# The first two batches' routing moved into the second attention layer of a two-layer attention and mixture-of-experts kernel

**Trace summary.** The page is one execution under the profiler, slowest core; times in us unless marked ns, Lnnn a source line. Parts: engine busy times, 40 slices in busy tenths (PEclk is TensorE's granted clock), DMA queues, the critical chain, the costliest instruction groups (busy, mean ns, idle before and its releaser), DMA issues.

```text
span 660.5 us, 12786 instructions
## 1 busy us (share of the span) xinstructions
PE 503.5 (76%) x4820; PEld 398.5 (60%) x4820; DVE 434.4 (66%) x865; ACT 281.3 (43%) x563; POOL 211.9 (32%) x165
## 2 busy tenths in 40 slices
PE   0259788987443888999766797089999999999950
PEld 0237566765332666767545364078888888888830
DVE  3997999998568699999428802055666656656600
ACT  4335565656354455564352111034444444445420
POOL 2000000000000000000000777506777877788881
PEclk9988999999966899999995799579999999999995
DMA  8999900000000000000004332356987779779523
GB/s 303 267 239 230 241 6 2 2 2 1 1 0 1 2 1 2 2 2 1 2 1 160 113 113 108 121 179 197 212 230 195 191 208 208 201 187 213 115 24 67
DMA packets 56719, 71.87 MB, mean 109 GB/s; under 512 B 11778, under 2 KB 45037, under 8 KB 56545
## 3 DMA queue, kind: packets, MB, share of 16 engines
q1 hardware_dynamic: 40272, 57.35, 30.0%
q0 software_dynamic: 16400, 13.87, 11.6%
HBM read 42.09 MB, written 37.04 MB: 120 GB/s over the span
## 4 chain that ended last, share of the span: by engine, by line
PE 40%; DVE 28%; POOL 12%; issue 11%; ACT 4%; DMA 2%; POOLq 1%; SPq 0%; DVEq 0%; ACTq 0%
PE S L920 11%; DVE negmax L1138 9%; POOL xe_rows L358 6%; PE PJ L933 6%; PE S L699 3%; DVE both L1006 3%; DVE fwd L994 3%; PE PJ L649 3%; PE S L730 3%; PE TB L905 3%; POOL odd_out L369 3%; POOL out L369 3%; PE S L717 3%; PE PJ L692 2%; PE S L734 2%
## 5 line engine op out<-in xcount | busy, mean ns | idle before, releaser
L920 PE MATMUL S<-xgT,wgu_s 128*128 128x384 f32 x576 | 109.7, 343 | 1.4 <-DVE hidden_f L1411 1.4
L358 POOL DMA_INDIRECT xe_rows<-x_tok,slot_i x48 | 47.7, 994 | 194.9 <-ACT x_tok L588 180.6
L920 PEld LDWEIGHTS S<-xgT,wgu_s 128*128 128x128 f32 x576 | 100.4, 191 | 1.9 <-issue 1.9
L369 POOL DMA_INDIRECT out<-sig,y_token x48 | 79.4, 1653 | 45.5 <-ACT sig L623 30.1
L369 POOL DMA_INDIRECT odd_out<-sig,y_token x48 | 78.2, 1628 | 19.1 <-issue 16.1
L933 PE MATMUL PJ<-x8m,hidden_f 128*128 128x256 f32 (+1 forms) x256 | 72.0, 391 | 1.4 <-ACT sig L623 1.4
L1138 DVE TENSOR_REDUCE negmax<-S 128x4 f32<-128x512 f32 x64 | 58.2, 952 | 21.2 <-PE S L699 21.2
L447 ACT ACTIVATE prob<-S 128x1536 f32<-128x1536 f32 x32 | 46.5, 1452 | 52.2 <-PE S L699 51.6
L1406 DVE TENSOR_TENSOR hidden_f<-ek,S 128x384 f32<-128x384 f32 x32 | 17.7, 554 | 59.6 <-ACT ek L606 59.6
L730 PE MATMUL S<-q_sb,k_sb 32*128 32x128 f32 (+1 forms) x512 | 36.4, 354 | 24.7 <-DVE negmax L1138 24.7
L933 PEld LDWEIGHTS PJ<-x8m,hidden_f 128*128 128x128 f32 (+1 forms) x256 | 45.0, 187 | 15.7 <-issue 12.4
(11 more groups left out here) (182 smaller groups left out, 983.5 us busy)
## 6 DMA issues: line engine op xcount, KB each, us to landing
xe_rows<-x8m SPq DMA_DIRECT2D x4, 3468.0 KB, 38.7
ratio<-xe_rows SPq DMA_DIRECT2D x32, 433.5 KB, 4.2
ek<-in_wgu SPq DMA_DIRECT2D x32, 384.0 KB, 4.6
x8m<-in_wd SPq DMA_DIRECT2D x32, 256.0 KB, 3.1
x<-in_x SPq DMA_DIRECT2D x1, 1024.0 KB, 7.0
odd_out<-x8m SPq DMA_DIRECT2D x1, 1024.0 KB, 27.8
out<-side SPq DMA_DIRECT2D x8, 128.0 KB, 5.0
out<-odd_out POOLq DMA_DIRECT2D x1, 1024.0 KB, 8.0
```

The lines of the kernel that those rows point to most:

```text
L358: eng.indirect_dma_start(xe_rows, bass.IndirectOffsetOnAxis(slot_i[:, t, k:k + 1], 0), x_tok[:, t, :], None, bounds_check=ROWS - 1, oob_is ...
L369: eng.indirect_dma_start((out, odd_out)[j % 2], bass.IndirectOffsetOnAxis(y_token[:, j, t:t + 1], 0), ye_sb[:, j % 2, t, :], None, bounds_ ...
L920: ins = eng.matmul(S[:, m, 0:CAP], fast(wgu_s[:, j % 2, a, k, m * P:(m + 1) * P]), fast(xgT[:, j % 2, b, k, :]), start=n == 0, stop=n == N ...
```

**Timings so far.**

| what | value |
|---|---|
| median of three runs | 662.6 us |
| the profiled execution's own time | 662.36 us |
| its span | 660.5 us |
| PE / DVE / ACT / POOL busy | 76% / 66% / 43% / 32% of the span |
| chain that ended last, whole span | PE 40%, DVE 28%, POOL 12%, issue 11% |
| line L358 POOL (scatters of the rows) | x48, 47.7 us busy, 994 ns each |
| TensorE granted clock, 320 to 345 us | 0.99 |
| TensorE granted clock, 384 to 430 us | 0.81 |
| the residual of the last batch, DVE | starts at 345.36 us |
| first shared-expert product, PE | 367.38 us |
| experts' stretch, 430 to 640 us, PE busy | 204.04 of 210 us |

**Computes.**

```python
scores = jax.nn.softmax(x2d @ wg_router.T, axis=-1)
topk_w, topk_idx = jax.lax.top_k(scores, TOP_K)
topk_w = topk_w / (jnp.sum(topk_w, axis=-1, keepdims=True) + 1e-20)
flat_idx = topk_idx.reshape(-1)
oh = jax.nn.one_hot(flat_idx, E, dtype=jnp.int32)
pos_in_e = jnp.take_along_axis(jnp.cumsum(oh, axis=0) - 1, flat_idx[:, None], axis=1)[:, 0]
C = CAP_FACTOR * (T * TOP_K // E)
valid = pos_in_e < C
xe = jnp.zeros((E, C, D), x2d.dtype).at[flat_idx, safe_pos].add(x_rep)
# gate, up and down products of each expert over xe, gathered back and weighted
sh = jax.nn.silu(x2d @ ws_gate) * (x2d @ ws_up) @ ws_down
```

**Patch.** The routing is cut in pieces that are called inside the attention loop for batches 0 and 1, during batches 2 and 3 of the second attention layer, on TensorE, VectorE and ScalarE. Their router products, turned rows and places are put in bank `TB[:, 0]`, which the attention uses for the turned maxima, between two uses of it. Group 0 is placed inside batch 3 of the attention, group 1 behind its last value product. Batches 2 and 3 are routed after the attention as before, with the shared expert's input products put between their router products. `x_tok` lies over the weights of layer 0 now and `chosen` over `x8` and `y8`. GpSimd's program is unchanged: it scatters a tile when its rows, weights and slots are there. `choose` and `place_group` keep their instructions; the subtraction of the maximum is split off `choose`.

```diff
+        x_tok = sb("x_tok", [P, NT, RW])
...
-        wq = [sb_early(f"wq{l}", [P, NC, C]) for l in range(2)]
-        wk = [sb_early(f"wk{l}", [P, NC, C]) for l in range(2)]
-        wv = [sb_early(f"wv{l}", [P, NC, C]) for l in range(2)]
-        wo = [sb_early(f"wo{l}", [P, NC, C]) for l in range(2)]
+        w1 = [sb_early(f"{n}1", [P, NC, C]) for n in ("wq", "wk", "wv", "wo")]
...
-        chosen = over(prob, 0, NT, TOPK, E)
+        wq, wk, wv, wo = ((over(x_tok, i * NC * C, NC, C), w1[i]) for i in range(4))
...
-        SCORING, PLACING = 13, 6
+        SCORING, PLACING, EARLY = 13, 6, 2
+        def chosen_at(lo, hi):
+            half = (x8, y8)[lo // (NT // 2)][:, :, :].rearrange("p c t -> p (c t)").bitcast(F32)
+            first = lo - lo % (NT // 2)
+            return half[:, (lo - first) * TOPK * E:(hi - first) * TOPK * E].rearrange("p (t k e) -> p t k e", k=TOPK, e=E)
+        def logits_at(t):
+            return TB[:, 0, t % GT * E:(t % GT + 1) * E] if t < EARLY * GT else PJ[:, t * E:(t + 1) * E]
+        def rows_at(t):
+            return TB[:, 0, t % GT * C:(t % GT + 1) * C] if t < EARLY * GT else TB[:, t % 2, 0:C]
+        def places_at(lo, hi):
+            at, first = (TB[:, 0, :], lo - lo % GT) if lo < EARLY * GT else (OB, 0)
+            return at[:, (lo - first) * E:(hi - first) * E]
...
+            def score_exp(q):
+                tiles = slice(q * GT, (q + 1) * GT)
+                eng.wait_ge(sem("logit_made"), q + 1)
+                eng.activation(score[:, tiles, :], logit[:, tiles, :], ACT.Exp).then_inc(sem("score_exp"), 1)
+            def row_out(t):
+                eng.wait_ge(sem("x_tok_mm"), (t // GT + 1) * GT if t < EARLY * GT else t + 1)
+                eng.activation(x_tok[:, t, 0:C], rows_at(t), ACT.Copy).then_inc(sem("x_tok_made"), 1)
...
+                        if L and b >= B - 2 and u == 3:
+                            for t in range(GT):
+                                row_out((b - B + 2) * GT + t)
...
+                        if L and (b, u) in ((B - 3, 3), (B - 2, 3)):
+                            sigmoid_x(1, b - B + 3)
+                            eng.preload_act_table_set("natural_log_exp_and_others")
+                        if L and b >= B - 2 and u == 2:
+                            score_exp(b - B + 2)
...
-            for b in range(B):
+            for b in range(EARLY, B):
                 sigmoid_x(1, b)
-            for q in range(GROUPS):
-                tiles = slice(q * GT, (q + 1) * GT)
-                eng.wait_ge(sem("logit_made"), q + 1)
-                eng.activation(score[:, tiles, :], logit[:, tiles, :], ACT.Exp).then_inc(sem("score_exp"), 1)
+            for q in range(EARLY, GROUPS):
+                score_exp(q)
                 for t in range(q * GT, (q + 1) * GT):
-                    eng.wait_ge(sem("x_tok_mm"), t + 1)
-                    eng.activation(x_tok[:, t, 0:C], TB[:, t % 2, 0:C], ACT.Copy).then_inc(sem("x_tok_made"), 1)
+                    row_out(t)
...
+                if L and v in (QUADS * (B - 2) + 3, QUADS * (B - 1) + 3):
+                    eng.wait_ge(sem("logit_made"), v // QUADS - B + 3)
+                if L and v == QUADS * (B - 1):
+                    eng.wait_ge(sem("x_tok_made"), GT)
+                if L and v == QUADS * (B - 1) + 2:
+                    eng.wait_ge(sem("placing"), 1)
...
+            def logits(q):
+                eng.wait_ge(sem("c3_made"), q + 1)
+                if q < EARLY:
+                    eng.wait_ge(sem("neg_out_1"), QUADS * (q + 2) + 3)
+                if q == EARLY:
+                    eng.wait_ge(sem("x_res_1"), B)
+                if q > EARLY:
+                    eng.wait_ge(sem("logit_made"), q)
+                for t in range(q * GT, (q + 1) * GT):
+                    for k in range(NC):
+                        ins = eng.matmul(logits_at(t), c_all[:, k, t * P:(t + 1) * P], w_router[:, k, :],
+                                         start=k == 0, stop=k == NC - 1)
+                ins.then_inc(sem("logit_mm"), 1)
+            def turn_tokens(t):
+                if t < EARLY * GT:
+                    eng.wait_ge(sem("logit_made"), t // GT + 1)
+                    eng.wait_ge(sem("neg_out_1"), QUADS * (t // GT + 2) + 4)
+                else:
+                    eng.wait_ge(sem("x_tok_made"), t - 1)
+                    eng.wait_ge(sem("placing"), PLACING * (EARLY - 1) + 1)
+                for k in range(NC):
+                    ins = eng.transpose(rows_at(t)[:, k * P:(k + 1) * P], c_all[:, k, t * P:(t + 1) * P], ident[:, :])
+                ins.then_inc(sem("x_tok_mm"), 1)
+            def places(q):
+                eng.wait_ge(sem("mask_made"), q + 1)
+                if q < EARLY:
+                    eng.wait_ge(sem("x_tok_made"), (q + 1) * GT)
+                    eng.wait_ge(sem("neg_out_1"), min(QUADS * (q + 3) + 2, B * QUADS))
+                else:
+                    eng.wait_ge(sem("placing"), PLACING * (q - 1) + 1)
+                t = q * GT
+                eng.matmul(places_at(t, t + GT), tri_b[:, :], mask_b[:, t:t + GT, :].rearrange("p t e -> p (t e)"),
+                           start=True, stop=False)
+                for before in range(t):
+                    eng.matmul(places_at(t, t + GT), ones_b[:, :], mask_b[:, before:before + 1, :].broadcast_to([P, GT, E]),
+                               start=False, stop=False)
+                for n in range(1, GT):
+                    ins = eng.matmul(places_at(t + n, t + GT), ones_b[:, :],
+                                     mask_b[:, t + n - 1:t + n, :].broadcast_to([P, GT - n, E]), start=False,
+                                     stop=n == GT - 1)
+                ins.then_inc(sem("place_mm"), 1)
...
+                        if L and b >= B - 2 and u == 1:
+                            eng.wait_ge(sem("moe_in"), 112)
+                            logits(b - B + 2)
+                        if L and b >= B - 2 and u == 2:
+                            turn_tokens((b - B + 2) * GT)
+                            turn_tokens((b - B + 2) * GT + 1)
+                        if L and (b, u) == (B - 1, 0):
+                            places(0)
                 pv(L, B * QUADS - 1)
+                if L:
+                    places(1)
...
-            logits(0)
-            for q in range(1, GROUPS):
+            for q in range(EARLY, GROUPS):
                 logits(q)
-                places(q - 1)
-            shared_in(0)
-            places(GROUPS - 1)
-            shared_in(1)
+                for t in range(q * GT, (q + 1) * GT):
+                    turn_tokens(t)
+                shared_in(q - EARLY)
+            places(2)
+            places(3)
...
-                apply(c_all[:, :, tok(b)], 1 + 2 * L, b, ("c8_made", "c3_made")[L], f"sig_{L}", b + 1, 2 * B * (L + 1))
+                apply(c_all[:, :, tok(b)], 1 + 2 * L, b, ("c8_made", "c3_made")[L], f"sig_{L}", b + 1, 3 * B + 1 + b if L else 2 * B)
...
+            def by_expert(q):
+                at = TB[:, 0, 0:GT * E] if q < EARLY else PJ[:, q * GT * E:(q + 1) * GT * E]
+                return at.rearrange("p (t e) -> p t e", t=GT)
+            def subtract_max(q):
+                at, g = SCORING * q, slice(q * GT, (q + 1) * GT)
+                eng.wait_ge(sem("logit_mm"), q + 1)
+                eng.tensor_reduce(logit_max[:, g], by_expert(q), AX.X, ALU.max).then_inc(sem("scoring"), 1)
+                eng.wait_ge(sem("scoring"), at + 1)
+                eng.tensor_tensor(logit[:, g, :], by_expert(q), along(logit_max[:, g], E), ALU.subtract)\
+                   .then_inc(sem("logit_made"), 1)
...
+                        if L and b >= B - 2 and u == 0:
+                            condition(1, b - B + 2)
+                        if L and b >= B - 2 and u == 1:
+                            subtract_max(b - B + 2)
+                        if L and b >= B - 2 and u == 3:
+                            choose(b - B + 2)
+                        if L and (b, u) == (B - 1, 0):
+                            place_group(0)
                 if L == 0:
-                    condition(L, 0)
-                scale_o(L, B - 1, 1)
-                if L == 0:
-                    condition(L, 1)
-                residual(L, B - 1)
-                for b in range(0 if L else 2, B):
-                    condition(L, b)
+                    condition(0, 0)
+                    scale_o(0, B - 1, 1)
+                    condition(0, 1)
+                    residual(0, B - 1)
+                    condition(0, 2)
+                    condition(0, 3)
+                else:
+                    scale_o(1, B - 1, 1)
+                    place_group(1)
+                    residual(1, B - 1)
+                    condition(1, 2)
+                    condition(1, 3)
+                    subtract_max(2)
+                    choose(2)
+                    subtract_max(3)
+                    choose(3)
+                    place_group(2)
```

(115 more changed lines are left out.)

**Forecast.** It took GpSimd's 48 serial scatters (61.0 us) to bound the stretch behind the second attention layer. 30.5 us less 4 us left about 26; less 12 in the attention, 14 us: 648 us predicted, range 639 to 657 us.

**Outcome.** Change in run time: -3.4%.

The changed kernel takes 641.4 us (median; 640.0 to 644.5) against 662.7 us before: the ratio is 0.966, with a 95% interval of 0.962 to 0.970, so 21.3 us are gained. The execution that was profiled took 644.5 us, the longest of the four, with a span of 642.4 us against 660.5 us before; the difference of the two spans, 18.1 us, is what the traces have to explain.

A forecast was written before the change was run, and what follows sets the result against it.

The forecast's parts named there:

- The rival: Behind the attention, scatters held until it ends: gain is scoring, turns and shared-expert blocks; time stays near 641 us, 3 more at most.
- 30.5 us of scatters off the end: GpSimd's queue behind the second attention layer: 24 of 48 scatters leave, 24 remain, 30.5 us of the 61.0 us.
- the scoring on VectorE: Batch 2 of the second attention: scoring with a conditioning and a subtraction adds some 6 us to VectorE's path.
- 4 us for batch 3: Batch 3 of the attention: extra logits, turns and placing in TensorE's order, and waits on the shared product bank, 4 us.
- 2 us for a lower clock: In the attention: the hole the scoring leaves may pull TensorE's clock down for a while, 2 us more.
- 12 us in all for the attention: Second attention layer: it ends about 12 us later, set against 26 us won behind it.
- The step that failed: Behind the attention: a block of shared-expert products between the two logit groups on TensorE adds 4 us.
- the clock of 0.50 for the stretch behind the attention: TensorE behind the attention: shared-expert block taken to run at clock 0.50, as before the change; 4 us added there.
- The feared way to a slower kernel: Last batch at clock 0.50, each step some 5 us longer: 32 us lost against 26 won, about 669 us; slower 0.07.

**Why the prediction's direction was right and its size too small.**

**The main cause of the gain is GpSimd's queue of scatters: 24 of its 48 no longer stand behind the routing of the last batches, which takes 31.5 us out (61.04 us from the first that waits to the last before, 29.56 us after).** Two runs show it. With the routing left early and only the scatters held until the attention had ended, the kernel took 662.7 us, as long as before the change. With the scatters held until the last batches were placed it took 677.1 us. (The kernel before took 663.2 us beside these two, and 662.7 us beside the change's 641.4 us.) Three kernels with the same early products and scorings, in which the queue of scatters starts at 334.6, 362.3 and 377.4 us, thus have the experts' first turn of rows at 413.2, 429.7 and 444.6 us. The rival, that the gain lay in routing work taken out of the row behind the attention whenever the scatters are issued, is refuted by the first of these two: that work was out of the row there as well. The early routing is what makes early scatters possible, and by itself it only costs.

The Trainium skill, in "DMA: Bandwidth & Descriptors", section "SWDGE vs HWDGE vs iDMA", says that a DMA issued from GpSimd has its descriptors computed in software on GpSimd's own cores, with one queue. The trace agrees: each scatter holds POOL for 0.98 us and the next starts 0.30 us later, 1.285 us apart, however long their rows have been ready.

Step by step, by the traces:

- The prediction took 30.5 us of scatters off the end, half of the queue. Measured 31.5 us. Right.
- It let the scoring on VectorE, which had no room in batch 2, cost 6 us there. Measured 6.45 us over batch 2, of which 4.4 us fall on the one step that holds the scoring. Right.
- It added 4 us for batch 3 and 2 us for a lower clock, 12 us in all for the attention. Measured 10.7 us: batch 3 cost 4.2 us with the clock's share in it, 1.75 us in the step whose turned scores took 1.24 us instead of 0.71 us (from its first turned scores to the exponentials 3.93 us, 325.32 to 329.25 us, against 2.18 us before, 315.02 to 317.20 us). The prediction added the two; here it was 1.3 us too high. With all scatters held back, the price stands alone: the kernel was 12.5 us slower than before the change by the ratio, and 11.3 us by the traces.
- **The step that failed is the 4 us that it charged because TensorE's order puts a block of shared-expert products between the two groups of router products. The first scatter of the last batches came only 0.4 us later behind the residual than before (17.45 against 17.02 us).** The block does delay the second group of router products, and VectorE waits 1.05 us for them. But the prediction took the clock of 0.50 for the stretch behind the attention from the kernel before; after the change it was 1.00 from 350 to 360 us and 0.83 from 360 to 370 us. At 0.50 the 4 us would have been near: by the rows of the kernel before, the turned rows, such a block and eight router products take 0.9 + 5.8 + 1.9 = 8.6 us, and VectorE's scoring beside them 5.2 us, so the wait would be about 3.4 us (an estimate from these rows). After the change the same three took 6.4 us, though the block itself, at 5.29 us, still ran mostly at the lower clock, and the first eight router products 1.08 us instead of 1.88 us, which paid for most of the wait that was left. With the scoring of batch 0 moved one step later, the clock was 1.00 through the whole block, the block took 3.60 us, and VectorE didn't wait for it at all. With the shared-expert blocks put behind the places of the last batches the last scatter came 1.07 us sooner (1.3 us counted from the residual), so that is about their cost, and the kernel took 643.9 us, not told apart from 641.4 us, because the shared expert was then the last to end.
- It had no term for the experts' start. Before, TensorE idled for 20.0 us ahead of the experts and the clock stood at 0.50 when they began; now the shared expert's last product ends 1.3 us ahead of their first turn, the clock is 1.00 there, and the stretch from the first turn to the end is 2.0 us shorter. With twelve scatters held back the hole and 1.9 us of this came back.

So the forecast was 30.5 - 4 - 12 = 14.5 us (14 us as rounded there) against 31.5 - 0.4 - 10.7 - 0.5 + 2.0 = 21.9 us by the traces, and 21.3 us by the medians. The time of 641.4 us lies inside the range of 639 to 657 us and 6.6 us under the likeliest value of 648 us. The larger parts of the 7.4 us between the two sums are the shared-expert block (3.6 us), the experts' start (2.0 us), the attention (1.3 us) and the scatters (1.0 us).

The feared way to a slower kernel, a clock of 0.50 through the whole last batch, didn't come: the matmuls behind the 5.5 us hole in TensorE were slow for some 4 us and the next step ran at 1.00 again. That was not certain: with the scoring one step later the matmuls behind a hole of 2.9 us were slow, and those from 334.7 us on, in the same step, were slow again. The Trainium skill, in "TensorE: Matmul & The Clock Gate", section "What's actually happening", calls the throttled state the default and says that activity releases it. The trace of the change agrees: the slow matmuls stand behind the hole, and with the engine working again the clock came back within the step.

What is left open: the second attention layer started 3.9 us later in the profiled execution of the changed kernel than in that of the kernel before (285.54 against 281.69 us at the same maxima). With the change the first turned scores of that layer ran at the lower clock there (1.24 us for 0.71 us), and no instruction that the change moved had run by then, though some tiles lie elsewhere in memory. Four of the five traces with the early routing have this delay of 3.9 to 4.4 us, and one has 0.9 us. The executions of one kernel differ by as much (640.0 to 644.5 us, and 661.2 to 668.7 us for the kernel before), so no run settles whether the change makes it more frequent.

**What to carry to other kernels.**

When a queue of short transfers, issued one after another by one engine, stands between two stages, what it costs there is the part that has to wait for the last input: 61.0 us of the queue before the change, 29.6 us after. Work that feeds the queue can be worth moving forward even onto a busy engine: here 10.7 us were paid for 31.5 us. Before a next step of this kind, look at what ends second: here the shared expert's last copy out of PSUM ended 0.8 us ahead of the reloaded rows (412.3 against 413.1 us), so a shorter queue alone would bring at most that.

**What the runs showed that was not expected.**

- A granted clock read from the kernel before was no price for a block that the change moves there: behind the attention it was 0.50 before, and 1.00 and 0.83 after in the ten-microsecond stretches from 350 us. Which of the changed steps sets it, no run shows.
- VectorE's idle time in batch 3 (4.0 and 5.3 us in two steps before) isn't room for a 5 us scoring and a placing in one step. Moved out of batch 2, where there is no idle time, the scoring won 4.4 us there. But it opened a new hole of 2.9 us in TensorE with slow matmuls behind it (1.19 us for 0.71 us), and the step after it took 2.5 us longer than with the change. Only 1.6 us were won.
- Holding the scatters cost more than their own length: with twelve put back, 15.4 us of issue became 18.4 us of span, through a start 2.1 us later and an experts' stretch 1.9 us longer, which began at a clock of 0.50 after TensorE's longer idle time. With 24 put back, 30.8 us became 34.1 us, with that stretch 2.7 us longer.
